# Row maxima of a window attention: masks moved from TensorE to GpSimd, with 24-row tiles and one key plane

## The diff under test

The score matmuls of a unit become four of 24 rows and 256 columns (two queries' blocks for two key heads), from one plane of keys; the mask matmuls, the mask constants and the blanking of the key planes are gone. ScalarE copies the far halves (512 of the 1024 columns) to SBUF, GpSimd masks them there, VectorE takes the maxima of the near halves from PSUM and of the far halves from SBUF, and the smaller of the two negated maxima at the end. The order strings of all engines and `EXTRA` are new.

```diff
-WINDOW = ["stats", "norm", "norm_t", "qkv", "stack_t"] + ["row_max"] * 8 + ["stack_t"] \
+WINDOW = ["stats", "norm", "norm_t", "qkv", "stack_t", "row_max"] + ["row_max", "far_max"] * 7 + ["far_max", "stack_t"] \
...
-EXTRA = {("norm_t", 1, 0): 12, ("gate_up", 2, 2): 4}
+EXTRA = {("router1", 0, 0): 4, ("router1", 0, 2): 5, ("norm_t", 1, 0): 8, ("stack_t", 1, 0): 6,
+         ("norm_t", 3, 3): 1, ("stack1_t", 1, 0): 1}
...
+        far_keys = [hid[s][:, HID - 2 * PSF:HID].rearrange("p (i g k) -> p i g k", i=2, g=KV) for s in range(STREAMS)]
+        far_top = both("far_top", [P, NT, HEADS])
...
-                        wait_read(pe, "row_max", s, TS * 4 - 1, 0)
+                        pe.wait_ge(far_max_then_stacked[s], ROW_MAXIMA)
...
                     wait_free(pe, "row_max", s, n, 0)
-                    if (s, n) == FIRST["row_max"]:
-                        pe.wait_ge(keys_blank, STREAMS)
-
-                    for g in range(0, KV, 2):
-                        pe.matmul(cols("row_max", s, n, 0, g // 2 * PSF, (g // 2 + 1) * PSF),
-                                  qT[s][:, m, t * P:(t + 1) * P], kT[s][:, g:g + 2, b * SEQ:(b + 1) * SEQ],
-                                  start=True, stop=False, skip_group_check=True)
-                    for half in range(2):
-                        o = cols("row_max", s, n, 0, half * PSF, (half + 1) * PSF) \
-                            .rearrange("p (g k) -> p g k", g=2)[:, :, (1 - k) * P:(2 - k) * P]
-                        far = (far_low if k == 0 else far_high)[:, None, :].to_broadcast([P, 2, P])
-                        last = pe.matmul(o, ident_b[:, :], far, start=False, stop=True,
-                                         skip_group_check=True)
+                    for mi in range(2):
+                        for gi in range(2):
+                            rows = slice((2 * gp + gi) * PART, (2 * gp + gi) * PART + USED)
+                            at = gi * PSF + mi * SEQ
+                            last = pe.matmul(cols("row_max", s, n, 0, at, at + SEQ), qT[s][rows, 2 * mp + mi, t * P:(t + 1) * P],
+                                             kT[s][rows, 0, b * SEQ:(b + 1) * SEQ], start=True, stop=True,
+                                             skip_group_check=True)
                     last.then_inc(full("row_max", s, n, 0), 1)
...
-                                         kT[s][rows, g, k * P:(k + 1) * P], qT[s][rows, 2 * jp:2 * jp + 2, :],
+                                         kT[s][rows, 0, k * P:(k + 1) * P], qT[s][rows, 2 * jp:2 * jp + 2, :],
...
-                        for g in range(KV):
-                            rows = slice(g * PART, (g + 1) * PART)
-                            last = act.activation(kT[s][rows, g, :], cols("stack_t", s, n, 2, 0, TOK)[rows, :], ACT.Copy)
-                        last.then_inc(read("stack_t", s, n, 2), 1)
+                        act.activation(kT[s][:, 0, :], cols("stack_t", s, n, 2, 0, TOK), ACT.Copy) \
+                            .then_inc(read("stack_t", s, n, 2), 1)
+
+                def row_max(s, n):
+
+                    k = n // 4 % TS
+                    wait_full(act, "row_max", s, n, 0)
+                    if n >= FAR_RING:
+                        act.wait_ge(far_max_then_stacked[s], n - FAR_RING + 1)
+                    act.activation(far_keys[s][:, n % FAR_RING],
+                                   cols("row_max", s, n, 0, 0, 2 * PSF)
+                                   .rearrange("p (g k) -> p g k", g=KV)[:, :, (1 - k) * P:(2 - k) * P], ACT.Copy) \
+                        .then_inc(far_scaled_tanh[s], 1)
...
+                def row_max(s, n):
+
+                    sign = 1 if n // 4 % TS == 0 else -1
+                    far = far_keys[s][:, n % FAR_RING]
+                    pool.wait_ge(far_scaled_tanh[s], n + 1)
+                    pool.affine_select(out=far, in_=far, compare_op=ALU.is_ge, fill=MASKED, base=0,
+                                       pattern=[[0, 4], [-sign, P]], channel_multiplier=sign) \
+                        .then_inc(masked[s], 1)
...
                 def row_max(s, n):
 
-                    t, m = n // 4, n % 4
-                    wait_full(dve, "row_max", s, n, 0)
-
-                    dve.tensor_reduce(qs[s][:, t, 4 * m:4 * m + 4, USED:USED + 1],
-                                      cols("row_max", s, n, 0, 0, 2 * PSF).rearrange("p (g k) -> p g k", g=KV),
+                    k = n // 4 % TS
+                    dve.wait_ge(far_scaled_tanh[s], n + 1)
+                    dve.tensor_reduce(of_unit(qs[s][:, n // 4, :, USED], n),
+                                      cols("row_max", s, n, 0, 0, 2 * PSF)
+                                      .rearrange("p (g m k) -> p g m k", g=2, m=2)[:, :, :, k * P:(k + 1) * P],
                                       AX.X, ALU.max, negate=True).then_inc(read("row_max", s, n, 0), 1)
+
+                def far_max(s, n):
+
+                    dve.wait_ge(masked[s], n + 1)
+                    far = dve.tensor_reduce(of_unit(far_top[s][:, n // 4, :], n),
+                                            far_keys[s][:, n % FAR_RING].rearrange("p (g m) k -> p g m k", g=2),
+                                            AX.X, ALU.max, negate=True)
+                    if n < ROW_MAXIMA - 1:
+                        far.then_inc(far_max_then_stacked[s], 1)
+                    else:
+                        link(far)
+                        settle()
+                        tops = qs[s][:, :, :, USED]
+                        dve.tensor_tensor(tops, tops.bitcast(F32), far_top[s][:, :, :], ALU.min) \
+                            .then_inc(far_max_then_stacked[s], 1)
```

More of the change, by code:

```diff
@@ L60 @@
 MASKED = -1e30
+ROW_MAXIMA = 8
+FAR_RING = 2
 SHARP = 15.0
@@ L97 @@
 ORDER = {
[L98 to L101, removed]
+    "tensor": ("0000011111003013313231023332223103120230212132213202555555555560820753201091000310210021010310213102"
+               "10213130e321e00301231e131ee230f130fe213f10ef21f321fef333f021h3012hh2310232ggh23hg23ggh0122g00100hghg"
+               "1023013031201321311333201322033232130223221322312062555555555571801029210111031003012132223332131015"
+               "101131131f11ff10f2f001100020f00ff0e0ee330e33301333e03ehhee33h222233h22012h232hgg22hhg22gg23110ggg012"
@@ L102 @@
                "00310233222323"),
[L103 to L111, removed]
+    "scalar": ("4000001441111031030233131233122023330122025223310212554555555608527350109000102102010101302131021021"
+               "3130321003012311312301302131021321033132301223232232310220100032011031201013531133302123322332302222"
+               "2113302625555555710829510111030012132223533110501311311010121102000303000333032233332122322222211001"
+               "0302332223"),
@@ new lines @@
+    "gpsimd": ("0132013201b3a2ca02d100b0c30001d00111121003311232003201321103310231210121333223302322123232320310a2bd"
+               "3c12cba102d1b301a13020d3ab3d21c2c032"),
+    "vector": ("0040010131004411032113021334013213332023432210022303210121132232023515255455555545680070022091122100"
+               "3030011003002003100110001131121121121313231113232332332332332233322222011001010100100103200133130312"
+               "1213213333200223331221200230232132213226135255555555557811001902120111201100133020313222331302313111"
+               "3102032000003233133312102222121003033101320120202310233222323"),
@@ L123 @@
           "split_router1", "split_router2", "split_gate_up", "qkv", "stack_t", "gate_up", "qkv1", "unit", "split1",
-          "router1", "router2", "window", "window_sums", "resonance"}
+          "router1", "router2", "row_max", "window", "window_sums", "resonance"}
 SPLIT = ("rW1", "rW2", "gate", "up")
@@ L167 @@
 NORMS = [NT * n for n in range(6)]
-PADS = ["blank_keys", "pad_heads", "pad_values", "pad_keys1", "pad_values1", "pad_queries1", "add_bias"]
+PADS = ["pad_heads", "pad_values", "pad_keys1", "pad_values1", "pad_queries1", "add_bias"]
 def schedule(engine, names):
@@ L441, in macaron_kernel @@
         q_high = per_stream("q_high")
-        q_stacked = per_stream("q_stacked")
+        far_max_then_stacked = per_stream("far_max_then_stacked")
         tanh_gate = per_stream("tanh_gate")
@@ L449, in macaron_kernel @@
         masked = per_stream("masked")
-        scaled_then_tanh = per_stream("scaled_then_tanh")
+        far_scaled_tanh = per_stream("far_scaled_tanh")
         def bank(step, s, n, i):
@@ L779, in window_values @@
                     sums = ("window_v", s, 0, 0)
-                    pe.wait_ge(masked[s], u + 1)
+                    pe.wait_ge(masked[s], ROW_MAXIMA + u + 1)
                     if u == 0:
@@ L850, in qkv1 @@
                 def qkv1(s, n):
-                    pe.wait_ge(scaled_then_tanh[s], 1)
+                    pe.wait_ge(far_scaled_tanh[s], ROW_MAXIMA + 1)
                     for i in range(NT // 2):
@@ L878, in stack1_t @@
                     if n == 0:
-                        pe.wait_ge(q_stacked[s], 1)
```

(23 more changed lines are left out.)

15 lines of the change are left out of this document (7 added, 8 removed).

## The computation

```python
# B = 32, S = 256, 16 query heads, 4 key heads, HEAD_DIM = 8, WIN = 128
Q = (x @ Wq.T).reshape(B, S, HKV, G, HEAD_DIM)
K = (x @ Wk.T).reshape(B, S, HKV, HEAD_DIM)
V = (x @ Wv.T).reshape(B, S, HKV, HEAD_DIM)
idx = jnp.arange(S)[:, None] + offs[None, :]        # offs from -128 to 128
valid = (idx >= 0) & (idx < S)
scores = jnp.einsum('bskgd,bswkd->bskgw', Q, K_win) * scale
scores = jnp.where(valid[None, :, None, None, :], scores, -jnp.inf)
attn = jax.nn.softmax(scores, axis=-1)
out = jnp.einsum('bskgw,bswkd->bskgd', attn, V_win)
```

## Where the time went without the edit

| | us |
|---|---|
| time, median of 3 runs | 308.62 (308.56 to 308.91) |
| the profiled execution's own time | 308.52 |
| its span on the slowest core | 306.8 |
| TensorE busy | 293.3 (96%) |
| VectorE busy | 202.9 (66%) |
| ScalarE busy | 175.0 (57%) |
| GpSimd busy | 103.1 (34%) |

### Profiler output for the unedited kernel

How to read it: one execution, slowest core, us unless ns; L and a number is a source line. 1 busy time by engine, 2 the same in 40 slices (tenths; PEclk the granted TensorE clock), 3 DMA queues, 4 the chain that set the end, 5 groups by cost and what they waited for, 6 DMA issues and landing times.

```text
span 306.8 us, 6650 instructions; the slowest of 8 cores (305.2 to 306.8 us)
## 1 busy us (share of the span) xinstructions
PE 293.3 (96%) x2467; PEld 234.1 (76%) x2467; DVE 202.9 (66%) x617; ACT 175.0 (57%) x384; POOL 103.1 (34%) x257
## 2 busy tenths in 40 slices
PE   7999998999999999999999998999989899999996
PEld 5799887998756554554699985999988657656696
DVE  3873586536897866835587558344999754646695
ACT  3654523345666685499954433334545688997831
POOL 4120036501500124136500033800536678673100
PEclk9999999999999999999999999999999979999999
DMA  7994000000000000000000000000000000000001
GB/s 133 308 339 172 3 0 3 0 2 0 3 0 0 2 0 3 0 2 0 2 3 0 2 0 2 0 3 1 2 0 1 2 0 3 2 0 3 2 19 53
DMA packets 2048, 8.24 MB, mean 27 GB/s; under 512 B 224, under 2 KB 992, under 8 KB 1760
## 3 DMA queue, kind: packets, MB, share of 16 engines
q1 hardware_dynamic: 2016, 7.81, 8.6%
HBM read 7.28 MB, written 0.52 MB: 25 GB/s over the span
## 4 chain that ended last, share of the span: by engine, by line
PE 74%; DVE 16%; ACT 6%; issue 2%; DMA 1%; POOL 0%; SPq 0%; DVEq 0%; ACTq 0%
PE psum L567 7%; PE psum L570 7%; PE psum L568 6%; PE psum L670 6%; PE psum L681 6%; PE psum L914 5%; PE psum L787 5%; PE psum L555 4%; PE psum L751 4%; DVE big_r L1603 4%; PE psum L771 4%; PE psum L897 3%; PE psum L707 2%; PE psum L547 2%; PE psum L840 2%
## 5 line engine op out<-in xcount | busy, mean ns | idle before, releaser
L1603 DVE TENSOR_REDUCE big_r<-psum 128x4 fp32r<-128x1024 f32 x32 | 37.7, 1221 | 8.8 <-PE psum L758 8.3
L1231 POOL TENSOR_TENSOR rstd<-var_eps,minus_half 128x2 f32<-128x2 f32 (+1 forms) x24 | 18.3, 762 | 70.1 <-DVE var_eps L1387 70.0
L567 PE MATMUL psum<-big_r,rW_halves 128*128 128x256 f32 x128 | 37.1, 290 | 0.2 <-DVE rW_halves L1443 0.2
L568 PE MATMUL psum<-big_r,rW_halves 128*128 128x256 f32 x128 | 35.8, 280 | 0.0
L570 PE MATMUL psum<-big_r,rW_halves 128*128 128x256 f32 x128 | 35.8, 280 | 0.0
L1088 ACT ACTIVATE hid<-psum 128x1024 f32<-128x1024 f32 x24 | 24.8, 1036 | 5.4 <-PE psum L771 3.7
L567 PEld LDWEIGHTS psum<-big_r,rW_halves 128*128 128x128 f32 x128 | 24.3, 190 | 1.0 <-DVE rW_halves L1443 0.6
L570 PEld LDWEIGHTS psum<-big_r,rW_halves 128*128 128x128 f32 x128 | 24.2, 189 | 0.0
L568 PEld LDWEIGHTS psum<-big_r,rW_halves 128*128 128x128 f32 x128 | 24.1, 188 | 0.0
L751 PE MATMUL psum<-kT_r,qT_r 128*128 128x512 f32 x64 | 22.9, 440 | 1.0 <-ACT kT_r L1152 0.5
L1428 DVE TENSOR_TENSOR big_r<-big,big_r 128x256 fp32r<-128x256 f32 x32 | 13.3, 422 | 15.5 <-ACT big_r L1000 15.2
(11 more groups left out here) (217 smaller groups left out, 788.8 us busy)
## 6 DMA issues: line engine op xcount, KB each, us to landing
w_expert<-w_expert_dram SPq DMA_DIRECT2D x2, 2048.0 KB, 17.8
kT<-w_router_dram SPq DMA_DIRECT2D x2, 512.0 KB, 9.5
qT<-w_quantised_dram SPq DMA_DIRECT2D x1, 576.0 KB, 21.8
w_dense<-w_dense_dram SPq DMA_DIRECT2D x1, 544.0 KB, 21.2
out_dram<-x SPq DMA_DIRECT2D x4, 128.0 KB, 2.2
x<-x_dram SPq DMA_DIRECT2D x1, 384.0 KB, 5.8
kT<-w_router_dram SPq DMA_DIRECT2D x1, 256.0 KB, 4.2
x<-x_dram SPq DMA_DIRECT2D x1, 128.0 KB, 2.4
```

The source lines that it names most:

```text
L567: pe.matmul(o, weights[0], high, start=start, stop=False)
L568: pe.matmul(o, weights[1], high, start=False, stop=False)
L1231: pool.tensor_tensor(rstd[s][:, 0:rows, :], var_eps[s][:, 0:rows, :], minus_half[:, 0:rows, :], ALU.pow) \
L1603: dve.tensor_reduce(qs[s][:, t, 4 * m:4 * m + 4, USED:USED + 1], cols("row_max", s, n, 0, 0, 2 * PSF).rearrange("p (g k) -> p g k", g=KV), ...
```

## On the chip

Change in run time: +4.9%.

The changed kernel takes 322.7 us (median of 10 runs, 320.48 to 325.37), the kernel before 308.69 us beside it (10 runs, 307.91 to 310.58). The ratio is 1.049, with a 95% interval of 1.045 to 1.054: slower by about 14 us. The profiled execution took 321.75 us, and the span of its slowest core is 320.0 us.

The account below looks back on a forecast made before the run. TensorE bounds the window attention and frees some 14 us; ScalarE then bounds it at 64 of 69 us, so at most 5 come out. Less the longer hand-over, 3.5 us were expected: 305.1 us, range 300.5 to 310.0.

Parts of the forecast that it names:

- TensorE sets the pace of the window stage, and 14 us of its work go: Window attention, 81 to 150 us: TensorE busy 67.3 of 69.0 us; 0.45 us freed in each of 32 units.
- the added fill-in matmuls: Extra matmuls on TensorE that come with the new orders; claimed to cost nothing visible.
- A new unit takes about 0.3 us: One unit of row maxima on TensorE, four products of 256 columns, about 0.3 us where it took 0.76.
- The bound moves to ScalarE: Window attention: ScalarE at 48.9 + 19.5 - 4.5 = 64 us becomes the bound, above TensorE's 53.
- the gain forecast: Whole kernel 3.5 us less; at most 5 of TensorE's 14 us come out in the window attention.
- The way to a slower kernel that was named: Row maxima's copies stand before ScalarE's exponentials; the stretch grows by about 3 us, to 311.5 us; slower had chance 0.28.

## Afterwards

### Why the prediction was wrong

The forecast was 305.1 us, from 300.5 to 310.0, and faster at 0.65; measured were 322.7 us against 308.7 beside it. The main cause: TensorE was granted 1.2 instead of 2.4 GHz for 31 to 52 us of the window stage (the stretch of the window attention, 81 to 150 us before), and on six of eight cores for 10 to 23 us more late in the kernel. Of the 13.2 us between the slowest cores, 8.6 arose by the end of the window stage and 4.6 behind it.

- **TensorE sets the pace of the window stage, and 14 us of its work go (failed).** The sum took every duration at 2.4 GHz and had no term for the clock. The kernel before was granted 2.4 GHz throughout the stage; all eight cores of the changed kernel fell. With the 24-row tiles and the one plane of keys alone put into the kernel before, masks on TensorE and orders as they were, the time was 327.4 us. Two cores of one of its executions that were alike up to 95 us ended the stage at 152.3 us with 7 us at 1.2 GHz and at 161.6 us with 35. So the tiles bring the fall, and the fall costs the time.
- **Why the clock falls (shown in part).** With two matmuls of constants over 128 rows added ahead of each unit of row maxima, seven of eight cores had 0 to 9 us at 1.2 GHz in the stage and one 40; with the same two over 24 rows, all had 54 to 82 us, with TensorE busy for 97 of 98 us on one of them. So the full-row work that the change took away as waste, products and masks, had a part in keeping the clock. It is not the whole of it: with the row maxima's products over all 128 rows again, but masks, copies and orders as changed, seven of eight cores still had 11 to 25 us. What else decides is open. The Trainium skill, in "TensorE: Matmul & The Clock Gate", Part 1, has the two levels, 1.2 and 2.4 GHz, and says that the gate follows how busy the array has been. The levels agree with the trace; busy time by itself didn't hold the clock here.
- **The new orders had no term (failed).** The prediction put them at nothing, and of the added fill-in matmuls it said that they cost nothing visible. Behind 235 us, in a part without row maxima, six of eight cores of the profiled execution fell a second time, for 10 to 23 us. With the orders and fill-in matmuls put back as before from the second mixture of experts on, the time was 318.3 us, 4.4 us less, and all behind the window stage took 155.4 to 156.5 us (154.8 to 155.8 before). The kernel before with the new orders from there on fell late on three of its eight cores too, for 10 to 17 us. The order and the fill-in matmuls (two in that part, where there were four) were not told apart.
- **A new unit takes about 0.3 us (mis-sized).** Measured at the full clock: 0.27 us next to other tiles, but 0.43 us between full-row matmuls, which is how most stand in the first part of the stage. That is a saving of 0.3 and not 0.45 us a unit, about 10 us. With tiles alone and the masks still on TensorE, a unit took 0.76 us at the full clock, no less than before. The Trainium skill, in "TensorEngine Tiling (Array Packing)", Key Properties, says that changing the tiling mode drains TensorE; the dearer lone unit agrees with it.
- **The bound moves to ScalarE (borne out, not isolated).** Its 32 copies took 0.60 us each, as forecast. In the version with full-row products for the row maxima a core that kept the full clock ended the stage at 157.0 us, 6 us later than before, with ScalarE busy for 68 of 76 us; VectorE waited 10.1 us there for the copies, and TensorE's weight loads 6.5 us for VectorE's maxima. So the gain forecast was doubtful even with the clock whole. With the two full-row matmuls of constants ahead of each unit, TensorE was busy for 77 of 79 us, and taking copy, mask and second maximum away ended the stage only about 1 us earlier.
- **The way to a slower kernel that was named**, copies that stand in front of the exponentials on ScalarE and make it 311.5 us, was a matter of 3 us of ScalarE; what came were 14 us, and mainly TensorE's clock.

What stays open: the changed kernel was never seen at the full clock. How much of the 5 us that even its best cores lose in the window stage is the clock and how much ScalarE or the new orders, no run here tells.

### What to carry to other kernels

Work of TensorE that looks like waste may be what keeps its clock: before thinning it, read the granted clock of the stretch, and price the new one at both levels. Where tiles of few rows replace full-row products, busy time is no sign that the clock will hold, so look at the granted clock of every core after such a change, in stages that it didn't touch as well. And added matmuls of constants that don't hold the clock are worse than none, as they run at the low clock too (340.5 us with one ahead of each unit, 322.7 us with none).

### What the runs showed of the hardware that was not expected

- The same program is granted different clocks on different cores of one execution: 7 to 51 us at 1.2 GHz in the window stage with the tiles alone put into the kernel before, 0 to 25 in the changed kernel with full-row products for the row maxima, which makes the slowest core, and so the time, a matter of the worst one.
- One matmul of constants ahead of each unit of row maxima (512 columns over 128 rows) made the changed kernel 17.8 us slower, where 32 of them are an estimated 8 us of work at the full clock (six in a row take 1.5 us). For 55 us of it TensorE was busy without a gap and stayed at 1.2 GHz.
- Four tiles of 24 rows and 256 columns with two mask matmuls behind them took 0.76 us from unit to unit, as much as the two full-row matmuls of 512 columns with the same masks (0.70 to 0.76).
- A pair of full-row matmuls of 512 columns takes 0.66 us ahead of a unit of four tiles and the tiles 0.43 us ahead of the next pair, where two units of tiles in a row take 0.55 us in all.
